# One of eight experts worked out densely while rows are scattered, seven left gathered, and share rows stored in long runs

## The chip, the cores and the metric

The kernel runs on one core of a Trainium2 chip. The metric is the device time of one execution in microseconds (us), the median of several. PE is TensorE, DVE is VectorE, ACT is ScalarE, POOL is GpSimd, SP is SyncE, which here only issues transfers and waits.

## The reference

Two gated residual blocks over x, 16 batches of 128 tokens of width 128. The first is slot attention on a context with three rounds of a gated recurrent unit, the second a mixture of eight experts, of which each token takes two, with a capacity of 640 rows per expert:

```python
x = x + tanh(g_xattn[0]) * slot_attention(layernorm(x), ctx_1024, ...)
x = x + tanh(g_ffn[0])   * moe(layernorm(x), Wg, W_in, W_out)

def moe(x, Wg, W_in, W_out):            # E=8, K=2, F=256, C=640, S=2048
    probs = softmax(x @ Wg); top_vals, top_idx = top_k(probs, 2)
    keep  = place_in_expert < C         # counted over first choices, then second ones
    gates = top_vals * keep / sum
    hid   = gelu(a) * g                 # a, g = split(rows @ W_in[e]), 256 wide each
    out   = hid @ W_out[e]
    y     = sum over both choices of gates * out
```

## The kernel before

**Attention.** The 16 batches go in four groups of four (`GB`), G = 4. Twelve steps (`NS`), three rounds over four groups, run software-pipelined, with every engine's instructions in an order written out by hand and semaphores between engines. The last steps of the groups end one after another, and the routing of a group starts as soon as its state is final.

**Routing.** For group g, `residual(g)` writes x1 (the input of the second block), `moments(g)` its mean and variance, `take_logits` and `pick` or `pick_root` the two chosen experts, `ranks(g)` on PE the place of each token in its expert, `route(g)` the row numbers `dest`, and `rows(g)` on ACT the normalised rows `rows_sb`. POOL then scatters each batch twice (`place`, once for each choice) into `windows` in device memory: 32 indirect transfers, each of 128 rows. `counts()` gives the number of rows of each expert, `gates()` the gate values.

**Experts.** After the last scatter SP reads the window of expert 0 (`read_window`), 640 rows. PE runs 20 matmuls whose result nobody reads (`idle_passes(20)`, started by the semaphore `nearly` that the 29th scatter sets), then transposes the window (`turn_window`, L967), runs six more idle ones, and goes through eight experts in turn: for each, four units of six matmuls on split operands (`unit`, L824 to L826, high and low halves of rows and of W_in), gelu on ACT (L694), a product on DVE (`hid`, L1494), `down` with W_out (L997), the copy `y` on ACT (L682), and five scatters by POOL (L504) into `shares`, two rows for each token. The last expert's rows go into a table of their own, `late`, so that `shares` can be loaded back while the last expert is still at work.

**End.** `load_shares(g)` for the four groups, `add_share` on DVE (L1511) for both rows of each token; then, once the late scatters have landed, `load_late(g)`, a third `add_share`, and `store_out(g)`.

## Time and profile before

| | us |
|---|---|
| median of three runs | 259.45 (259.29 to 260.88) |
| the profiled execution | 261.18 |
| its span, first to last instruction | 259.4 |
| of it from the start to the last group's final residual (L1212) | 145.0 |
| rest of the routing, to the first expert matmul | 145.0 to 172.4 |
| eight experts | 172.4 to 241.7 |
| from there to the end | 241.7 to 259.4 |

The profiled execution takes 1.8 us more than its span. The profile comes from one execution. Its views are: windows (how busy each engine is in a stretch, the clock that TensorE was granted as a share of 2.4 GHz, the load of the DMA engines), the timeline of one engine (start, duration, source line, tiles, and in brackets how long the engine sat idle ahead and who ended that), and the chain of waits that leads back from the last instruction.

### The profile page before, as it was taken

The numbers are of one execution on the slowest core, as the hardware profiler recorded it, in microseconds if no ns is written. First come the engines' busy times: TensorE is split into PE (matmuls) and PEld (weight loads), VectorE is DVE, ScalarE is ACT, GpSimd is POOL, SyncE is SP. The second block draws the span as 40 slices with busy tenths as digits, with TensorE's granted clock in tenths as the row PEclk, the third lists the DMA queues.
The fourth block names the chain that finished last, engine by engine and source line by source line (L and its number), as shares of the span: only waits on it lengthen the run. The fifth ranks groups of instructions, "written<-read, shape, count | busy, mean of one in ns | idle before, by whom it ended". The sixth has DMA issues, their size and how long they took to land.

```text
span 259.4 us, 3831 instructions
## 1 busy us (share of the span) xinstructions
PE 184.6 (71%) x1108; PEld 153.5 (59%) x1108; DVE 163.2 (63%) x526; ACT 116.7 (45%) x355; POOL 144.0 (55%) x157
## 2 busy tenths in 40 slices
PE   2795789999999999987821300978888899396100
PEld 1584678888888887736311300357787889295100
DVE  6769839888889888878466646024533445132595
ACT  4247066877788778281611121044545444243000
POOL 5544993466767777555770667203465557715700
PEclk9999799999999999979575555699999999869655
DMA  6999500000000000000110111223442444101857
GB/s 178 211 386 397 207 0 0 4 0 0 4 1 0 3 0 0 1 23 31 54 52 12 42 44 52 56 80 103 147 117 85 138 134 137 61 8 43 300 175 211
DMA packets 20502, 22.69 MB, mean 87 GB/s; under 512 B 2601, under 2 KB 15237, under 8 KB 20481
## 3 DMA queue, kind: packets, MB, share of 16 engines
q1 hardware_dynamic: 13941, 16.07, 19.5%
q0 software_dynamic: 2304, 4.27, 4.9%
q10 hardware_dynamic: 4236, 2.10, 2.8%
q8 instruction: 9, 0.15, 0.3%
q14 instruction: 12, 0.10, 0.1%
HBM read 11.27 MB, written 11.68 MB: 88 GB/s over the span
## 4 chain that ended last, share of the span: by engine, by line
PE 53%; DVE 12%; issue 12%; DMA 6%; another core or an unknown queue 5%; ACT 5%; POOL 5%; POOLq 1%; SPq 0%; DVEq 0%; ACTq 0%
PE bank L824 7%; PE bank L826 7%; PE bank L825 7%; PE bank L851 5%; PE bank L776 4%; PE bank L997 4%; POOL windows L481 4%; PE updates L811 3%; PE updates L826 2%; PE bank L800 2%; PE bank L790 2%; PE updates L819 2%; DMA x_tok<-in_x_dram 2%; PE bank L967 2%
## 5 line engine op out<-in xcount | busy, mean ns | idle before, releaser
L504 POOL DMA_INDIRECT shares<-y,idx x35 | 34.7, 992 | 39.1 <-ACT y L682 27.5
L481 POOL DMA_INDIRECT windows<-rows_sb,dest x32 | 31.8, 994 | 20.1 <-issue 9.7
L997 PE MATMUL bank<-wout_w,hid 128*128 128x128 f32 x160 | 23.2, 296 | 7.9 <-DVE hid L1494 6.9
L997 PEld LDWEIGHTS bank<-wout_w,hid 128*128 128x128 f32 x160 | 20.9, 207 | 9.9 <-DVE hid L1494 8.4
L1494 DVE TENSOR_TENSOR hid<-act_a,bank 128x384 f32<-128x384 f32 (+1 forms) x16 | 7.8, 488 | 29.6 <-ACT act_a L694 18.5
L448 POOL TENSOR_TENSOR diff<-slotsT,cand 128x512 f32<-128x512 f32 x10 | 12.8, 1282 | 21.4 <-ACT cand L585 21.4
L565 ACT ACTIVATE bank<-bank,nmax,rstd_c 77x128 f32<-77x128 f32 x48 | 19.9, 415 | 1.0 <-DVE nmax L1128 1.0
L1005 PE MATMUL updates<-ones_b 128*128 128x512 bf16 x26 | 8.6, 501 | 12.1 <-issue 12.1
L625 ACT ACTIVATE rows_sb<-x,nmr,rs 128x128 f32<-128x128 f32 x16 | 6.6, 483 | 21.9 <-DVE nmr L1232 14.5
L423 POOL TENSOR_TENSOR state_lo<-slotsT,state_hi 128x512 fp32r<-128x512 f32 x12 | 15.4, 1284 | 0.9
L682 ACT ACTIVATE y<-bank 128x384 f32<-128x384 f32 (+1 forms) x16 | 6.9, 436 | 19.1 <-PE bank L997 11.8
L421 POOL TENSOR_TENSOR state_hi<-slotsT,zeros 128x512 fp32r<-128x512 f32 x12 | 15.4, 1287 | 0.0
L1494 DVE TENSOR_TENSOR hid<-act_a,updates 128x384 f32<-128x384 f32 (+1 forms) x16 | 7.8, 487 | 12.1 <-ACT act_a L694 8.9
L824 PE MATMUL bank<-state_hi,whh_hi 128*128 128x512 f32 x36 | 15.1, 420 | 0.0
L398 POOL TENSOR_TENSOR rs<-ve,neg_half 128x4 f32<-128x4 f32 x6 | 6.2, 1033 | 14.6 <-DVE ve L1052 11.4
L826 PE MATMUL bank<-state_hi,whh_lo 128*128 128x512 f32 x36 | 14.2, 395 | 0.0
L776 PE MATMUL bank<-score_w,slotsT 128*128 128x77 f32 (+1 forms) x96 | 13.4, 285 | 1.2 <-ACT slotsT L551 0.7
L825 PE MATMUL bank<-state_lo,whh_hi 128*128 128x512 f32 x36 | 14.2, 393 | 0.0
L824 PE MATMUL bank<-winT_hi,w_in_hi 128*128 128x384 f32 (+1 forms) x32 | 11.3, 353 | 3.7 <-issue 3.0
L851 PE MATMUL bank<-upd_all,wih_all 128*128 128x512 f32 x18 | 12.7, 864 | 1.4 <-ACT upd_all L592 1.4
L776 PEld LDWEIGHTS bank<-score_w,slotsT 128*128 128x128 f32 x96 | 12.5, 203 | 1.7 <-ACT slotsT L551 0.9
L1005 PEld LDWEIGHTS updates<-ones_b 128*128 128x128 bf16 x26 | 3.1, 123 | 16.8 <-issue 15.7
(213 smaller groups left out, 578.4 us busy)
## 6 DMA issues: line engine op xcount, KB each, us to landing
windows<-blank SPq DMA_DIRECT2D x8, 330.0 KB, 6.7
win<-windows SPq DMA_DIRECT2D x8, 330.0 KB
win_w<-in_L_ffn_W_in_dram SPq DMA_DIRECT2D x8, 256.0 KB
shares<-zeros SPq DMA_DIRECT2D x4, 512.0 KB, 5.9
share_in<-shares SPq DMA_DIRECT2D x4, 512.0 KB, 4.2
x_tok<-in_x_dram ACTq DMA_DIRECT2D x4, 256.0 KB, 5.3
wout_w<-in_L_ffn_W_out_dram SPq DMA_DIRECT2D x8, 128.0 KB
late<-zeros SPq DMA_DIRECT2D x4, 256.0 KB, 5.6
```

Of the source, the lines that this page charges most:

```text
L421: pool.tensor_tensor(hi, state, zeros[:, 0:GN], ALU.add).then_inc(S["hi_ok"], 1)
L423: pool.tensor_tensor(lo, state, hi, ALU.subtract).then_inc(S["split_ok"], 1)
L481: pool.indirect_dma_start(windows, bass.IndirectOffsetOnAxis(dest[:, b, k:k + 1], 0), rows_sb[:, b, :], None, bounds_check=E * WIN - 1, oo ...
L504: pool.indirect_dma_start(rows_to, bass.IndirectOffsetOnAxis(idx[:, e % 2, c:c + 1], 0), y[:, e % 2, c, :], None, bounds_check=last_row, o ...
L565: last = nc.scalar.activation(turn_ps[0:M, j * K:(j + 1) * K], turn_ps[0:M, j * K:(j + 1) * K], ACT.Exp, bias=nmax[:, j:j + 1], scale=rstd ...
L776: last = nc.tensor.matmul(score_ps[:, j * (M + E):j * (M + E) + width], slotsT[:, b, :], score_w[:, b, 0:width], start=True, stop=True)
L824: nc.tensor.matmul(out, w_hi, x_hi, start=start, stop=False)
L825: nc.tensor.matmul(out, w_hi, x_lo, start=False, stop=False)
L826: return nc.tensor.matmul(out, w_lo, x_hi, start=False, stop=stop)
L851: return nc.tensor.matmul(out[:], wih_all[:, c, :], upd_all[:], start=start, stop=True)
L997: last = nc.tensor.matmul(bank[6 + half][:, (c - HALF[half][0]) * D:(c - HALF[half][0] + 1) * D], hid[:, h, f, c * P:(c + 1) * P], wout_w[ ...
L1494: nc.vector.tensor_tensor(hid[:, h, f, c0:c1], act_a[:, u % 2, 0:c1 - c0], bank[2 * (u % 2) + 1][:, 0:c1 - c0], ALU.mult).then_inc(S["hid_ ...
```

## The change

Expert 7 is no longer gathered. All 2048 tokens go through it (`whole_unit`, `whole_down`, `take_whole`) on the normalised rows, and its result is multiplied with `gate_whole`, which is zero where a token did not choose it. This work stands between the routing steps, on every engine. Experts 0 to 6 stay as they were (NE = 7); slot p of the weights holds expert 7 for p = 0 and expert p - 1 for the others. The table `late` is gone: the loads of `shares` wait for all scatters, each token's rows lie so that a partition reads 4 KB in a row for a group, and ACT scales the second row of groups 1 to 3. `first_weights` on POOL makes the low halves of the first two W_in. The core of the diff:

```diff
-            eng.dma_start(share_in[:, g * GB:(g + 1) * GB].rearrange("p b k d -> p b (k d)"),
-                          shares[g * GN * TOPK:(g + 1) * GN * TOPK, :]
-                          .rearrange("(b p k) d -> p b (k d)", p=P, k=TOPK)).then_inc(ld_share[g], 16)
-
-        def load_late(eng, g):
-            eng.dma_start(late_in[:, g * GB:(g + 1) * GB, :], late[g * GN:(g + 1) * GN, :]
-                          .rearrange("(b p) d -> p b d", p=P)).then_inc(ld_late[g], 16)
+            eng.dma_start(share_in[:, g * GB:(g + 1) * GB].rearrange("p b k d -> p (b k d)"),
+                          shares.rearrange("(p b k) d -> p b (k d)", p=P, k=TOPK)[:, g * GB:(g + 1) * GB, :]
+                          .rearrange("p b f -> p (b f)")).then_inc(ld_share[g], 16)
...
+            def load_in(p):
+                sp.dma_start(win_w[:, p % 2, :], W_in[weights_of(p)]).then_inc(S[f"ld_win{p % 2}"], 16)
+
+            def load_out(p):
+                sp.dma_start(wout_w[:, p % 2], W_out[weights_of(p)].rearrange("(c p) h -> p c h", p=P))\
+                    .then_inc(S[f"ld_wout{p % 2}"], 16)
+
+            for p in range(2):
+                load_in(p)
+                load_out(p)
...
-                sp.dma_start(late[g * GN:(g + 1) * GN].rearrange("(p c) d -> p (c d)", p=P), zeros[:, 0:GN])\
-                    .then_inc(S["prefilled"], 16)
+            for p in range(2, 4):
+                sp.wait_ge(S["w_first_ok"], p - 1)
+                load_in(p)
...
+            for e in range(2):
+                read_window(e, e)
+            sp.wait_ge(S["whole_out"], G)
+            load_out(2)
+            for e in range(2, NE):
+                read_window(e, e % 2)
+                if e > 2:
+                    sp.wait_ge(S["w_in_ok"], e - 2)
+                    load_in(e + 1)
                 sp.wait_ge(S["outB_done"], e - 1)
-                sp.dma_start(wout_w[:, h], W_out[e].rearrange("(c p) h -> p c h", p=P))\
-                    .then_inc(S[f"ld_wout{h}"], 16)
+                load_out(e + 1)
...
-            sp.wait_ge(S["shared0"], 16 * CH * (E // 2))
-            sp.wait_ge(S["shared1"], 16 * CH * (E // 2 - 1))
+                sp.wait_ge(S[f"shared{h}"], 16 * CH * ((NE + 1 - h) // 2))
             for g in range(G):
                 load_shares(sp, g)
-            sp.wait_ge(S["late_sent"], 16 * CH)
-            for g in range(0, G, 2):
-                load_late(sp, g)
...
 
+            def first_weights(p):
+
+                pool.wait_ge(S["w_first_hi"], p + 1)
+                pool.tensor_tensor(w_in_lo[:, p, :], win_w[:, p, :], w_in_hi[:, p, :], ALU.subtract)\
+                    .then_inc(S["w_first_ok"], 1)
...
+            for e in range(NE):
                 pool.wait_ge(S["idx_ok"], e + 1)
...
+            def x_hi(g):
+
+                act.wait_ge(S["xT_done"], g + 1)
+                nc.scalar.activation(state_hi[:, g * GB:(g + 1) * GB, :].rearrange("p b k -> p (b k)"),
+                                     bank[4 + g % 2][:], ACT.Copy).then_inc(S["xT_hi_ok"], 1)
+
+            def whole_gelu(u):
+
+                act.wait_ge(S["whole_unit"], u + 1)
+                if u > 1:
+                    act.wait_ge(S["whole_hid"], u - 1)
+                nc.scalar.activation(act_a[:, u % 2, :], whole_ps(u, 0)[:], ACT.Gelu).then_inc(S["whole_gelu"], 1)
+
+            def take_whole(c):
+
+                act.wait_ge(S["whole_out"], c + 1)
+                nc.scalar.activation(state_of(c), whole_out_ps(c)[:], ACT.Copy).then_inc(S["whole_taken"], 1)
+
+            x_hi(0)
+            x_hi(1)
+            first_hi(1)
+            whole_gelu(0)
+            rows(2)
+            whole_gelu(1)
+            whole_gelu(2)
+            x_hi(2)
+            whole_gelu(3)
+            take_whole(0)
+            rows(3)
+            whole_gelu(4)
+            whole_gelu(5)
+            take_whole(1)
+            x_hi(3)
             route_exp()
-
+            take_whole(2)
+            whole_gelu(6)
+            whole_gelu(7)
+            take_whole(3)
...
+            def whole_unit(u):
+
+                c, f = u // FC, u % FC
+                pe.wait_ge(S["xT_ok"], c + 1)
...
+                else:
+                    pe.wait_ge(S["whole_hid"], u - 1)
+                for k in range(2):
+                    cut = slice(k * F + f * P, k * F + (f + 1) * P)
+                    hi, lo = (t[:, c * GB:(c + 1) * GB, :].rearrange("p b k -> p (b k)") for t in (state_hi, state_lo))
+                    last = product(whole_ps(u, k)[:], w_in_hi[:, 0, cut], w_in_lo[:, 0, cut], hi, lo, True, True)
+                last.then_inc(S["whole_unit"], 1)
...
+            def whole_down(c):
+
+                pe.wait_ge(S["ld_wout0"], 16)
+                pe.wait_ge(S["whole_hid"], FC * (c + 1))
...
+                else:
+                    pe.wait_ge(S["whole_taken"], c - 1)
+                for j in range(GB):
+                    for f in range(FC):
+                        last = nc.tensor.matmul(whole_out_ps(c)[:, j * D:(j + 1) * D],
+                                                hid[:, c % 2, f, j * P:(j + 1) * P], wout_w[:, 0, f, :],
+                                                start=(f == 0), stop=(f == FC - 1))
+                last.then_inc(S["whole_out"], 1)
...
+            turn_rows(0)
+            turn_rows(1)
+            whole_unit(0)
             ranks(2)
             logits(3)
             turn_state(s)
+            whole_unit(1)
+            whole_unit(2)
+            turn_rows(2)
+            whole_down(0)
+            whole_unit(3)
             ranks(3)
-
+            whole_unit(4)
             pe.wait_ge(S["before_ok"], G + 1)
-            nc.tensor.matmul(bank[7][:, 0:E], ones_b[:], before[:, G, 0:E], start=True, stop=True)\
+            pe.wait_ge(S["rank_out"], G)
+            nc.tensor.matmul(count_ps, ones_b[:], before[:, G, 0:E], start=True, stop=True)\
                 .then_inc(S["cnt_done"], 1)
-
+            whole_down(1)
+            whole_unit(5)
+            turn_rows(3)
+            whole_down(2)
+            whole_unit(6)
+            whole_unit(7)
+            whole_down(3)
...
+            def whole_hid(u):
+
+                c, f = u // FC, u % FC
+                dve.wait_ge(S["whole_gelu"], u + 1)
+                if c > 1:
+                    dve.wait_ge(S["whole_out"], c - 1)
+                nc.vector.tensor_tensor(hid[:, c % 2, f, 0:GN], act_a[:, u % 2, :], whole_ps(u, 1)[:], ALU.mult)\
+                    .then_inc(S["whole_hid"], 1)
+
+            x_lo(0)
...
+            x_lo(1)
+            whole_hid(0)
             take_logits(3)
             residual(3)
             moments(3)
             pick_root(3)
+            whole_hid(1)
             root(3, 8)
+            x_lo(2)
             root(3, 9)
             shift(3)
             route(3)
+            whole_hid(2)
             counts()
+            whole_hid(3)
+            whole_hid(4)
             gate_args()
-            gates()
+            whole_hid(5)
+            x_lo(3)
+            start_gates()
+            finish_gates()
+            whole_hid(6)
+            whole_hid(7)
...
+                    if 1 <= e <= G:
+                        whole_add(e - 1, u)
+
+            def whole_add(c, j):
+
+                b = c * GB + j
+                if j == 0:
+                    dve.wait_ge(S["gate_ok"], 1)
+                    dve.wait_ge(S["rows_ok"], B)
+                    dve.wait_ge(S["whole_taken"], c + 1)
+                last = nc.vector.scalar_tensor_tensor(x1[:, b, :], slotsT[:, b, :], gate_whole[:, b:b + 1], x1[:, b, :],
+                                                      ALU.mult, ALU.add)
+                if j == GB - 1:
+                    last.then_inc(S["whole_sum"], 1)
...
+            def add_shares(g):
+
+                c = slice(g * GB, (g + 1) * GB)
+                dve.wait_ge(ld_share[g], 16)
+                dve.wait_ge(S["whole_sum"], g + 1)
+                add_share(g, lambda b: share_in[:, b, 0, :], lambda b: gate[:, b, 0:1], S["sum_ok"])
+                dve.wait_ge(S["sum_ok"], g + 1)
+                if g == 0:
+                    add_share(g, lambda b: share_in[:, b, 1, :], lambda b: gate[:, b, 1:2], S["out_ready"])
+                else:
+                    dve.wait_ge(S["scaled"], g)
+                    nc.vector.tensor_tensor(x1[:, c, :], share_in[:, c, 1, :], x1[:, c, :], ALU.add)\
+                        .then_inc(S["out_ready"], 1)
```

**PE after the ranks of the last group.** Before, where `L955` counts, `L1005` are the idle passes and `L967` transposes the first window:

```order
L887 MATMUL bank0<-oh,tri 128x64
L955 MATMUL bank7<-before,ones_b 128x8 [waits before_ok]
L1005 MATMUL updates<-ones_b 128x512 [waits nearly]
L1005 MATMUL updates<-ones_b 128x512 x19
L967 MATMUL bank4<-ident,win 128x128 [waits win_read0]
L967 MATMUL bank4<-ident,win 128x128 x3
```

Now, from the transposes of the last group's rows (`L1025`) on; `L1060` is `whole_down`, `L891` begins a `whole_unit`, `L1093` are the idle passes:

```order
L1025 MATMUL bank5<-ident,rows_sb 128x128 [waits xT_ok,rows_ok]
L1025 MATMUL bank5<-ident,rows_sb 128x128 x3
L1060 MATMUL bank1<-wout_w,hid 128x128 [waits whole_taken,whole_hid,ld_wout0]
L1060 MATMUL bank1<-wout_w,hid 128x128 x7
L891 MATMUL updates<-state_hi,w_in_hi 128x512 [waits whole_hid,w_first_ok,xT_ok]
...
L891 MATMUL bank6<-state_hi,w_in_hi 128x512 [waits whole_hid,w_first_ok,xT_ok]
...
L1060 MATMUL bank0<-wout_w,hid 128x128 [waits whole_taken,whole_hid,ld_wout0]
L1060 MATMUL bank0<-wout_w,hid 128x128 x7
L1093 MATMUL updates<-ones_b 128x512 [waits nearly]
L1093 MATMUL updates<-ones_b 128x512 x19
L1104 MATMUL bank4<-ident,win 128x128 [waits win_read0]
```

Behind the count PE had nothing left but the wait for `nearly`; now the last units and two `whole_down` stand ahead of that wait, and the 20 passes and the first window's transposes behind them.

**SP between the zero fills and the first window read.** Before, then now; `win_w` holds the weights W_in:

```order
L327 DMA shares<-zeros 128x1024
L329 DMA late<-zeros 128x512
L337 TENSOR_LOAD start [waits nearly,scattered,start_ok]
L337 ISA x2
L342 ISA
L342 DMA win<-windows 128x660
```

```order
L342 DMA shares<-zeros 128x1024 x4
L326 DMA win_w<-in_L0_ffn_W_in_dram 128x512 [waits w_first_ok] x2
L353 TENSOR_LOAD start [waits nearly,scattered,start_ok]
L353 ISA x2
L358 ISA
L358 DMA win<-windows 128x660
```

Two weight loads have moved ahead of the window read, and the second of them waits for POOL's second `first_weights`, which POOL runs behind all its scatters.

**DVE at the end of routing.** Before, from the last group's row numbers (`L1324`) on:

```order
L1321 TENSOR_TENSOR dest_f<-brow,rk 128x4
L1322 SCALAR_TENSOR_TENSOR dest_f<-rk,brow 128x4
L1324 TENSOR_TENSOR dest<-dest_f,far 128x8 [waits route_step]
L1329 COPY cnt<-bank7 128x8 [waits cnt_done]
L1330 TENSOR_SCALAR inside<-cnt 128x8 [waits route_step]
L1332 TENSOR_TENSOR start<-first_row,inside 128x8 [waits inside_ok]
L1336 TENSOR_TENSOR earg<-srt 128x128
```

Now, with `L1461` for the same row numbers, `L1596` for the products of the dense expert and `L1588` for the low half of the transposed rows:

```order
L1461 TENSOR_TENSOR dest<-dest_f,far 128x8 [waits route_step]
L1596 TENSOR_TENSOR hid<-act_a,updates 128x512 [waits whole_gelu]
L1466 COPY cnt<-bank0 128x8 [waits cnt_done]
L1467 TENSOR_SCALAR inside<-cnt 128x8 [waits route_step]
L1469 TENSOR_TENSOR start<-first_row,inside 128x8 [waits inside_ok]
L1596 TENSOR_TENSOR hid<-act_a,bank7 128x512 [waits whole_gelu]
L1596 TENSOR_TENSOR hid<-act_a,updates 128x512 [waits whole_out,whole_gelu]
L1473 TENSOR_TENSOR earg<-srt 128x128
L1475 TENSOR_TENSOR earg<-earg,rs1 128x128 [waits rs1_ok,route_step]
L1596 TENSOR_TENSOR hid<-act_a,bank7 128x512 [waits whole_out,whole_gelu]
L1588 TENSOR_TENSOR state_lo<-bank5,state_hi 128x512 [waits xT_hi_ok]
```

Four products and a subtraction have come between the row numbers and the gates, and each of them waits for ACT.

## Rows read from the trace of the kernel before

**Rows 1.** Windows by stage: length, busy us of PE/PEld/DVE/ACT/POOL, PEclk, DMA, GB/s.

```profile
150.00:162.00 12.00, 0.07 (x1) 0.07 (x2) 5.97 (x31) 2.47 (x6) 8.79 (x9) 0.50 0.16 51
...
172.44:180.19 7.75, 6.82 (x49) 6.41 (x50) 3.49 (x8) 3.72 (x9) 0.97 (x1) 1.00 0.25 77
218.53:232.41 13.88, 9.54 (x52) 8.77 (x51) 3.40 (x8) 4.17 (x10) 6.60 (x8) 0.75 0.12 39
...
241.70:259.40 17.70, 0.00 (x0) 0.00 (x0) 13.14 (x48) 0.33 (x1) 3.93 (x4) 0.52 0.76 239
```

**Rows 2.** Timeline of POOL: start, duration, line, idle before and its releaser.

```profile
154.45 0.97 POOL L481 DMA_INDIRECT windows<-rows_sb,dest  x1 [0.93 <-issue]
```

**Rows 3.** Chain that ended last: last scatter to first expert matmul.

```profile
163.44 2.15 DMA windows<-rows_sb,dest
...
166.74 3.03 DMA win<-windows
...
172.44 0.41 PE bank L824
```

**Rows 4.** Windows of 1 us; PE busy first, PEclk third from the right.

```profile
133.00:134.00 1.00, 0.00 (x0) 0.00 (x0) 0.97 (x7) 0.00 (x0) 0.89 (x1) 0.58 0.20 68
166.00:167.00 1.00, 1.00 (x3) 0.30 (x2) 0.00 (x0) 0.00 (x0) 0.00 (x0) 0.50 0.00 0
168.00:169.00 1.00, 1.00 (x5) 0.29 (x3) 0.00 (x0) 0.00 (x0) 0.00 (x0) 1.00 0.70 251
```

**Rows 5.** Timeline of PE: prices at either clock.

```profile
100.05 0.40 PE L826 MATMUL bank<-state_hi,whh_lo 128*128 128x512 f32 x1
100.29 0.39 PE L824 MATMUL bank<-state_hi,whh_hi 128*128 128x512 f32 x1
...
161.93 7.11 PE L1005 MATMUL updates<-ones_b 128*128 128x512 bf16 x20 [12.13 <-issue]
...
230.95 1.71 PE L997 MATMUL bank<-wout_w,hid 128*128 128x128 f32 x8 [0.18 <-DVE hid L1494]
```

**Rows 6.** Timeline of DVE: routing without and with scatters beside it.

```profile
110.56 0.21 DVE L1315 TENSOR_TENSOR prod<-oh,bank 128x64 f32<-128x64 bf16 x1
...
111.40 0.17 DVE L1324 TENSOR_TENSOR dest<-dest_f,far 128x8 int32<-128x8 f32 x1
...
123.63 0.68 DVE L1170 TENSOR_TENSOR diff<-slotsT,cand 128x512 f32<-128x512 f32 x1
...
144.99 0.75 DVE L1212 SCALAR_TENSOR_TENSOR x<-bank,tg,x_tok 128x512 f32<-128x512 f32 x1 [0.69 <-PE bank L800]
...
149.71 0.16 DVE L1271 TENSOR_TENSOR root_t<-root_t,ve 128x4 f32<-128x4 f32 x1
...
153.48 0.17 DVE L1324 TENSOR_TENSOR dest<-dest_f,far 128x8 int32<-128x8 f32 x1 [1.14 <-DVE dest_f L1322]
...
155.52 0.18 DVE L1342 TENSOR_TENSOR to_last<-who,eid 128x32 f32<-128x32 uint32 x1
...
157.08 0.28 DVE L1348 TENSOR_REDUCE behind<-second 128x16 f32<-128x128 f32 x1 [0.41 <-DVE second L1346]
...
161.36 0.17 DVE L1363 TENSOR_TENSOR gate_last<-to_last 128x16 f32<-128x16 f32 x1
```

**Rows 7.** Chain: first and last of five stalls in the expert stage.

```profile
192.97 1.94 another core or an unknown queue
...
235.90 3.26 another core or an unknown queue
```

**Rows 8.** Chain and timeline of the tail.

```profile
245.60 3.62 DMA late<-y,idx
249.24 3.27 DMA late_in<-late
243.19 8.99 DVE L1511 SCALAR_TENSOR_TENSOR x<-share_in,gate,x 128x128 f32<-128x128 f32 x32 [2.80 <-DMA share_in<-shares]
252.54 4.29 DVE L1511 SCALAR_TENSOR_TENSOR x<-late_in,gate_last,x 128x128 f32<-128x128 f32 x16 [0.35 <-DMA late_in<-late]
```

193 lines of the change are left out of this document (109 added, 84 removed).

## The prediction

> **What bounds the kernel now.** I read the windows by stage first, then the timelines of POOL, PE and DVE around the change, and the chain of waits last. The reader is to see four stretches. Up to the last group's residual at 145.0 the attention bounds, and the change hardly touches it. From there to the first expert matmul POOL bounds: between 150 and 162 PE is busy 0.07 us of 12, and POOL 8.8 [rows 1]. The last group's eight scatters start at 154.45 [rows 2], the last one at 163.44, it lands 2.15 later, the window read starts at 166.74 and takes 3.03, and the experts start at 172.44 [rows 3]. Then come eight experts, 172.44 to 241.7, or 8.66 us each, but unevenly: the first takes 7.75 with PE busy for 6.8, the seventh 13.88 [rows 1]. Five stalls, from the 1.94 us at 192.97 to the 3.26 at 235.90, make 13.4 us together [rows 7]; most of them stand before an ACT instruction whose inputs were ready, and I can't name their cause. Last is the tail, bound by landing, loading and adding the late rows.
>
> **The expert that goes: -8.7 us.** One period leaves the stage. An undisturbed one is worth 7.0 (69.3 less 13.4, by eight), the mean 8.66, and 13.88 goes if it is the disturbed one that isn't repeated [rows 1, 7]. I take the mean, as nothing tells whether the stalls follow the number of experts.
>
> **The tail: +2.3 us.** Before, loading and adding the shares (8.99 us of DVE from 243.19) lay beside the last expert's scatters; what counted was the last scatter issued at 245.60, landed 3.62 later, 3.27 for the late rows, 4.29 of adding, and the stores after 256.83 [rows 8]. Now all of `shares` is loaded after the last landing. That landing no longer shares the DMA engines with 2 MB of loads: 2.15, as at the window scatters [rows 3], for 3.62, or -1.5. The first load takes 3.8 (issued at 239.40 before, used at 243.19). DVE then needs 8 adds of 0.28 for group 0, which is 2.25, and for three more groups 4 adds and one 128x512 sum, 1.12 + 0.65 = 1.77 each [rows 6, 8]; ACT's scaling lies beside that. So 3.8 + 2.25 + 5.3 = 11.35 from landing to the last sum, where it was 256.83 - 249.22 = 7.6. Sum +3.75 - 1.5 = +2.3. It is +3.8 if the landing gets no faster, and +1.0 if longer runs bring the first load down to 3.27 and the adds of groups overlap better.
>
> **The dense expert: hidden in POOL's stretch only in part, +10.1 us at the first window.** Its work on PE is 8 units of 6 matmuls of 512 columns. Their spacing at full clock is 0.24 [rows 5], so 1.4 a unit and 2.8 at half; 4 downs of 8 matmuls at 1.71 at half clock [rows 5], so 0.9 at full; 4 times 4 transposes, some 0.5 or 1.0. That is 17 us at full and 33 at half clock, in a stretch of 27 in which PE had nearly nothing to do. By volume it fits. But it is a chain through four engines in an order written by hand, and ranks, row numbers and gates now stand in the same queues. Followed:
>
> Group 2's routing is later by one subtraction (0.68, [rows 6]) or by POOL's new one, which pushes its first scatters; I take 1.0, so the last residual starts at 146.0 for 144.99. From there to `whole_hid(1)` DVE does what took 4.9 before (144.99 to 149.87, [rows 6]): product ready at 151.5. `whole_down(0)`, unit 3 and the ranks are behind it on PE, 0.9 + 1.4 + 0.5 at full clock: 154.4, where ranks ended at 149.3 before. The row numbers took 1.0 without scatters beside them (110.56 to 111.57) and come at 155.5, for 153.65 before [rows 6]. So the last eight scatters start at 156.0 and not 154.45, +1.5 (POOL ran out of work only at 154.5). They cost nothing more, because PE is later still.
>
> PE has meanwhile waited 2.2 us for `whole_hid(2)` at 156.6. Before, after PE had gone idle at 131.2 the granted clock fell to half (0.58 in 133 to 134), and with the idle passes running from 161.93 it was still 0.50, or 1.2 GHz, in 166 to 167 and 1.00, or 2.4 GHz, in 168 to 169 [rows 4, 5]. So I price at half from here: unit 4 to 159.4, the count 0.3, `counts()` 1.4 with scatters beside it, product 3 at 161.8, `whole_down(1)` 163.5, unit 5 166.3, transposes of group 3 167.3, ACT's two copies 168.3, `x_lo(3)` 169.0. Then the gates on DVE: 6.0 before, from 155.52 to 161.53, with waits of 0.4 and more at one step in three [rows 6]; the scatters are over by then, so 4.4. Products 6 and 7 wait in DVE's queue behind the gates: 174.7. Units 6 and 7 lie beside the gates and bring the clock back. `whole_down(3)` to 175.6. Only now does PE come to the wait for `nearly`, long fulfilled, and the 20 idle passes, which were hidden by the window's read, are in the open: 7.11 before, with most of it at half clock [rows 5]; 4.3 all at full clock. The first transposes start at 179.9, for 169.8 before: +10.1. SP's read, held up by the weight load that waits for POOL's subtraction, lands near 174 and is not what is late.
>
> The bounds: with the clock full all the way the same sum gives the transposes at 175.8, +6.0. With half clock before 154 too (+2.7), hindered gates (+1.6) and passes at 7.1 (+2.8) it gives 187, +17. I take the middle sum, since its clock is that of the nearest rows.
>
> The 16 adds of `gate_whole` (0.28 each) stand beside experts in which DVE is busy 3.5 us of 7.75 [rows 1] and cost nothing.
>
> **A rule against the rows.** The 128x512 products and subtractions read one operand from PSUM. Beside scatters, DVE's small dependent steps waited 1.14 before `dest` and 0.41 before a reduction, where the same `dest` had waited for nothing without scatters [rows 6]. The Trainium skill (SBUF — State Buffer, Who interferes with whom) says that a DVE instruction with at most one SBUF input outside the two-port modes does not contend with GpSimd, and that a reduction never does. By that rule the dense steps go unhindered, as the sum above has them; by the reduction's row, 12 of them could cost 0.4 each, 5 us more, which is inside the upper bound.
>
> **The sum.** +10.1 - 8.7 + 2.3 = +3.7: a span of 263.1 for 259.4, 264.9 for the profiled 261.18, and 263.2 for the median of 259.45. I say 263.0.
>
> **Rivals.** *Full clock, no change.* PE's gaps in 150 to 170 may stay too short for the clock to fall. For it speaks that PE has more to do there than ever before; against it the 2 us waits at products 2 and 3. 6.0 - 8.7 + 2.3 = -0.4: 259.0.
> *The stalls go with the expert, faster.* The 13.88 us period is a cluster of stalls around POOL's backlog at 219 to 226 [rows 1]. If the shifted stage has no such cluster, 13.9 goes and not 8.7: 10.1 - 13.9 + 2.3 = -1.5, or 258.0, and 253.9 if the clock is full as well. Against it: smaller stalls stood in three other experts. This is the case on the other side; it decides once the stage gives back more than 12.4 us, or 8.3 with full clock.
> *The dense chain drags the gates and the idle passes far out, much slower.* Half clock throughout and hindered DVE steps: +15 - 8.7 + 2.3 = 268.
> *The change does not hide what it says it hides*: if PE's 20 passes were started late by a chain that ends only after 180, that is the same mechanism as the last, with the same price.
>
> **How the numbers follow.** Main sum 0.42 (262 to 265). Full clock 0.22 (258 to 261). Stalls gone 0.21, a third of it together with full clock (253 to 259). Long chain 0.15 (266 to 271). The range 255.5 to 268.5 leaves one in ten on either side. 1% is 2.6 us, about what a measurement of this kernel can tell from no change: faster 0.17, within 0.33, slower 0.50.
>
> **What would show it.** In the changed kernel's timeline of PE: 20 idle passes that begin after a `whole_down`, not at `nearly`, with no DMA wait before the first transposes; these start near 180. The clock at half in 157 to 168. POOL's last eight scatters from about 156. DVE at the gates until about 173, PE waiting for two products behind them. Seven experts in about 61 us. The first share load on the chain, and 14 us from the last landing to the end. It is wrong if the dense work ends before 170, if the expert stage shrinks by much more than 9 us, or if the loads of `shares` run faster than DVE adds.

## The result and the profile after

Ten executions of the kernel before on the same chips took 260.68 us in the median (257.34 to 262.3), ten of the changed kernel 265.92 (263.68 to 270.64). The ratio is 1.0216 with a 95% interval of 1.0162 to 1.027: slower by 5.6 us, where 3.7 were forecast. The ratios and their intervals leave out executions that took over 1.5% more than the fastest of the same kernel, while the medians hold them all. The time lies in the range given; the forecast was 2.9 us below it. The profiled execution of the changed kernel took 269.0 us, one of its longer ones, with a span of 266.3, against 261.18 and 259.4. Of that difference 2.1 us lie ahead of the first group's residual, and nothing shows that they come from the change: in the thirteen traces of the changed kernel and its variants, whose code up to there is nearly the same, that residual starts between 104.0 and 107.8 us, and in the kernel before at 105.7.

First the same stages as before, by windows (length, busy us of PE/PEld/DVE/ACT/POOL, clock, DMA share, GB/s): last residual to the window's transposes, first expert matmul to the last scatter's issue, and from there to the end.

```profile
148.16:183.94 35.78, 26.98 (x144) 20.60 (x144) 15.94 (x74) 11.65 (x20) 15.80 (x16) 0.88 0.20 58
186.51:249.86 63.35, 49.20 (x338) 46.06 (x338) 27.22 (x69) 25.35 (x60) 33.40 (x35) 0.94 0.27 82
249.86:266.30 16.44, 0.00 (x0) 0.00 (x0) 7.51 (x23) 3.83 (x12) 0.97 (x1) 0.50 0.60 198
```

The same three stretches of the kernel before, cut at the same places:

```profile
144.99:169.81 24.82, 7.73 (x30) 2.96 (x30) 10.74 (x66) 2.47 (x6) 14.53 (x15) 0.55 0.21 61
172.44:245.60 73.16, 56.89 (x387) 53.00 (x387) 28.73 (x70) 29.35 (x70) 38.62 (x39) 0.93 0.35 108
245.60:259.40 13.80, 0.00 (x0) 0.00 (x0) 10.77 (x40) 0.00 (x0) 1.01 (x1) 0.50 0.68 205
```

So +11.0, -9.8 and +2.6 us. With the 2.1 us ahead of the first residual and 1.1 us between the first and the last residual this is the 6.9 us between the spans. PE's busy time in the first stretch went from 7.7 to 27.0 us: the dense work is not hidden in POOL's time, as POOL's own work there (14.5 and 15.8 us) would allow, it is now what is longest. PE's timeline shows the end of it (start, duration, line, operands, count, idle before); it answers to the idle passes in [rows 5].

```profile
160.17 0.61 PE L891 MATMUL updates<-state_hi,w_in_hi 128*128 128x512 f32 x1 [1.92 <-DVE hid L1596]
160.59 0.63 PE L892 MATMUL updates<-state_lo,w_in_hi 128*128 128x512 f32 x1
...
164.30 3.39 PE L1060 MATMUL bank<-wout_w,hid 128*128 128x128 f32 x16 [1.34 <-DVE inside L1467]
...
168.93 0.60 PE L1025 MATMUL bank<-ident,rows_sb 128*128 128x128 f32 x4
170.54 2.02 PE L1060 MATMUL bank<-wout_w,hid 128*128 128x128 f32 x16 [1.02 <-issue]
...
177.76 2.02 PE L1060 MATMUL bank<-wout_w,hid 128*128 128x128 f32 x16 [2.16 <-issue]
179.62 4.48 PE L1093 MATMUL updates<-ones_b 128*128 128x512 bf16 x20
183.94 0.71 PE L1104 MATMUL bank<-ident,win 128*128 128x128 f32 x5
```

The passes stand behind the last `whole_down`, and the transposes follow them with no wait for the window. Two other places were not in the forecast. One is DVE's routing of group 0 beside POOL's new subtraction, with the row of POOL first; `brow` took 0.16 beside no subtraction in group 1.

```profile
111.20 1.27 POOL L477 TENSOR_TENSOR w_in_lo<-win_w,w_in_hi 128x512 fp32r<-128x512 f32 x1
```

```profile
111.26 1.24 DVE L1441 TENSOR_SCALAR brow<-who 128x8 f32<-128x8 uint32 x1
...
124.42 0.16 DVE L1441 TENSOR_SCALAR brow<-who 128x8 f32<-128x8 uint32 x1
```

The other is ACT, in the dense chain and in the experts. It stands idle for 1.5 to 3 us ahead of copies and gelus whose inputs are ready, as in the stalls of [rows 7]; `remote` in the bracket means that the profile names no engine of this core that ended the wait:

```profile
137.39 0.60 ACT L687 ACTIVATE state_hi<-bank 128x512 fp32r<-128x512 f32 x1 [3.02 <-remote]
140.92 0.60 ACT L687 ACTIVATE state_hi<-bank 128x512 fp32r<-128x512 f32 x1 [2.93 <-remote]
...
206.01 0.62 ACT L734 ACTIVATE w_in_hi<-win_w 128x512 fp32r<-128x512 f32 x1
209.08 0.38 ACT L754 ACTIVATE act_a<-updates 128x256 f32<-128x256 f32 x1 [2.44 <-remote]
217.79 0.39 ACT L754 ACTIVATE act_a<-updates 128x256 f32<-128x256 f32 x1 [2.38 <-remote]
```

The second copy's transposes had ended by about 135.2 on PE, the gelu's matmuls at 206.6. The figure in brackets is all idle time, so a part of it can be a wait for an input, as 0.3 us of the first row is.

### The profile page after: what moved, and what is told of

It is laid out like the page before. It is cut to its first block, busy times and chain, and to the rows that moved or that the text cites. A ratio compares the mean times of both kernels' runs of the same rounds, so it can differ in the third digit from the quotient of the medians.

```text
span 266.3 us, 4010 instructions
## 1 busy us (share of the span) xinstructions
PE 201.5 (76%) x1187; PEld 168.8 (63%) x1187; DVE 166.4 (63%) x520; ACT 128.8 (48%) x377; POOL 141.3 (53%) x154
## 3 DMA queue, kind: packets, MB, share of 16 engines
q0 software_dynamic: 2144, 3.76, 4.3%
## 4 chain that ended last, share of the span: by engine, by line
PE 60%; DVE 11%; issue 9%; ACT 8%; another core or an unknown queue 5%; DMA 5%; POOLq 1%; POOL 1%; SPq 0%; DVEq 0%; ACTq 0%
PE bank L891 7%; PE bank L892 7%; PE bank L893 7%; PE bank L1140 4%; PE bank L843 4%; PE bank L1060 4%; PE updates L878 3%; PE bank L918 3%; PE updates L893 2%; DMA share_in<-shares 2%; PE bank L857 2%; PE updates L886 2%; PE updates L891 2%; PE bank L867 2%
## 5 line engine op out<-in xcount | busy, mean ns | idle before, releaser
L1140 PE MATMUL bank<-wout_w,hid 128*128 128x128 f32 x140 | 19.2, 285 | 10.8 <-DVE hid L1662 10.7
L1140 PEld LDWEIGHTS bank<-wout_w,hid 128*128 128x128 f32 x140 | 17.0, 194 | 12.5 <-DVE hid L1662 12.1
L1662 DVE TENSOR_TENSOR hid<-act_a,bank 128x384 f32<-128x384 f32 (+1 forms) x14 | 6.8, 488 | 17.0 <-ACT act_a L754 16.7
L1662 DVE TENSOR_TENSOR hid<-act_a,updates 128x384 f32<-128x384 f32 (+1 forms) x14 | 6.8, 488 | 14.4 <-ACT act_a L754 12.2
L891 PE MATMUL bank<-state_hi,whh_hi 128*128 128x512 f32 x36 | 15.1, 419 | 0.0
L1060 PE MATMUL bank<-wout_w,hid 128*128 128x128 f32 x64 | 9.5, 309 | 6.9 <-issue 5.5
L843 PE MATMUL bank<-score_w,slotsT 128*128 128x77 f32 (+1 forms) x96 | 13.4, 285 | 1.2 <-ACT slotsT L568 0.7
L1060 PEld LDWEIGHTS bank<-wout_w,hid 128*128 128x128 f32 x64 | 8.8, 221 | 7.7 <-issue 7.7
L843 PEld LDWEIGHTS bank<-score_w,slotsT 128*128 128x128 f32 x96 | 12.5, 203 | 1.7 <-ACT slotsT L568 0.9
L754 ACT ACTIVATE act_a<-updates 128x384 f32<-128x384 f32 (+1 forms) x14 | 6.1, 438 | 14.8 <-remote 8.7
L878 PE MATMUL updates<-v_one,probs 78*128 78x129 f32 x96 | 12.8, 275 | 0.0
L742 ACT ACTIVATE y<-bank 128x384 f32<-128x384 f32 (+1 forms) x14 | 6.1, 436 | 13.5 <-PE bank L1140 13.4
```

What stands on the lines that cost most here:

```text
L843: last = nc.tensor.matmul(score_ps[:, j * (M + E):j * (M + E) + width], slotsT[:, b, :], score_w[:, b, 0:width], start=True, stop=True)
L878: last = nc.tensor.matmul(upd_ps(j), probs[:, s % 2, j, :], v_one[:, g * GB + j, :], start=True, stop=True)
L891: nc.tensor.matmul(out, w_hi, x_hi, start=start, stop=False)
L1060: last = nc.tensor.matmul(whole_out_ps(c)[:, j * D:(j + 1) * D], hid[:, c % 2, f, j * P:(j + 1) * P], wout_w[:, 0, f, :], start=(f == 0), ...
L1140: last = nc.tensor.matmul(bank[6 + half][:, (c - HALF[half][0]) * D:(c - HALF[half][0] + 1) * D], hid[:, h, f, c * P:(c + 1) * P], wout_w[ ...
```

## The experiments

Each kernel is the changed kernel with one edit (11 and 12 with several), timed against the kernel before on the same chip. The ratios are to that kernel; the changed kernel's own is 1.0216. Small differences between the ratios of two variants say little: those of runs 4, 7 and 10, whose edits shortened no stretch of the traces, lie between 1.0126 and 1.0196. Most readings below therefore rest on stretches of the traces.

**1. No idle passes.**

```diff
             pe.wait_ge(S["nearly"], 16)
-            idle_passes(20)
             turn_window(0)
             idle_passes(6)
```

> The changed kernel without the 20 idle passes between the last whole_down and the first window's transposes; the six after them stay. Theory (the passes stand in the open): the passes took 4.48 us from 179.62 in the changed kernel and the window had landed before, so first transposes 4.3 earlier, 265.9 - 4.3 = 261.6, or 1.003 of the kernel before. Rival (the window, or the clock, is what is late): SP's read or the copies hold the first expert, or its matmuls fall to half clock without the passes, and 0 to 2 us are won: 264 to 266, 1.013 to 1.02.

Measured: 1.0022 (0.9968 to 1.0076), 262.94 us. The first transposes follow the last down at once, and the experts' matmuls run at 0.18 us apart for 384 columns, full clock, from the first on:

```profile
175.24 2.02 PE L1060 MATMUL bank<-wout_w,hid 128*128 128x128 f32 x16 [1.46 <-issue]
177.10 0.71 PE L1104 MATMUL bank<-ident,win 128*128 128x128 f32 x5
...
179.92 0.33 PE L892 MATMUL bank<-winT_lo,w_in_hi 128*128 128x384 f32 x1
180.09 0.34 PE L893 MATMUL bank<-winT_hi,w_in_lo 128*128 128x384 f32 x1
```

The theory holds: the passes were in the open, and nothing else was waiting behind them. They had nothing to warm either, since the dense work ahead of them keeps PE busy. This alone takes back nearly all that the change cost.

**2. The dense work left out.** The transposes of rows, units, gelus, products, downs and copies are gone, on all engines, with the waits on them (some 30 lines, such as these):

```diff
-            whole_down(1)
-            whole_unit(5)
-            turn_rows(3)
-            whole_down(2)
-            whole_unit(6)
-            whole_unit(7)
-            whole_down(3)
```

> The changed kernel with the dense expert's work left out: no transposes of rows, no units, gelus, products, downs and copies; the seven experts, the weights' early split, the 16 adds with gate_whole and the new tail stay. The output lacks expert 7. Theory (dense work costs 10 at the first window, one expert less gives 8.7, the tail costs 2.3, the weights' split 1): 260.7 - 8.7 + 2.3 + 1.0 = 255.3, or 0.98 of the kernel before, with the first transposes near 171, the passes hidden again, and 61 us for seven experts. Rival (the missing gain is in the stage or the tail and not in the dense work): 259 or more, 0.993 and up.

Measured: 0.9748 (0.9683 to 0.9814), 255.18 us against 261.65. By windows:

```profile
146.10:171.30 25.20, 7.23 (x29) 2.81 (x30) 10.18 (x65) 1.95 (x5) 15.85 (x16) 0.57 0.23 65
173.94:236.51 62.57, 48.84 (x338) 45.81 (x338) 27.13 (x69) 25.71 (x61) 33.46 (x35) 0.94 0.27 83
```

The first stretch is that of the kernel before again, within 0.4 us, where it is 36.7 to 37.4 in the four variants that keep the dense chain as it is (runs 3, 4, 7, 8). One expert less, the new tail and the weights' split give 6.5 us together; the dense work costs 10.6 to 12.2 by this stretch and 12.2 by the ratios.

**3. POOL's subtraction moved into its idle time.**

```diff
             rstd_rows(0)
-            first_weights(0)
...
                 if g == 0:
+                    first_weights(0)
                     rstd_rows(1)
```

> The changed kernel with POOL's subtraction first_weights(0) moved behind the first group's first four scatters, into POOL's idle time. In the changed kernel it ran at 111.20 to 112.47, and DVE's brow beside it took 1.24 us for 0.17. Theory (a small DVE step with one SBUF input was held by the subtraction, on the path): brow 0.17 again, all behind it 1.1 earlier, 264.8, or 1.016. Rival (the time before 130 is the path of the updates on PE, not the routing): 265.9, 1.020, with brow short all the same.

Measured: 1.0146 (1.0084 to 1.0209), 265.43 us. From the first to the second residual there are 12.2 us again, as in the kernel before, where the changed kernel and the nine variants that keep the subtraction in its place have 12.9 to 13.2; runs 11 and 12, which move it as this one does, have 12.2 too. So the second residual comes 1.0 us later, and this is the cause. That it reaches the end is not shown: from the first to the last residual it takes 39.6 us here and 38.8 to 40.3 with the subtraction in its place, and the intervals of the ratios overlap.

**4. Shares in short runs, as before.** `load_shares` and the row numbers in `rows_sb` as in the kernel before, all else changed.

```diff
-                          shares.rearrange("(p b k) d -> p b (k d)", p=P, k=TOPK)[:, g * GB:(g + 1) * GB, :]
-                          .rearrange("p b f -> p (b f)")).then_inc(ld_share[g], 16)
+                          shares[g * GN * TOPK:(g + 1) * GN * TOPK, :]
+                          .rearrange("(b p k) d -> p b (k d)", p=P, k=TOPK)).then_inc(ld_share[g], 16)
```

> The changed kernel with the shares laid out and loaded as before, token by token in 1 KB pieces (two rows of 512 bytes) for 4 KB a partition and group. Theory (DVE's adds bound the tail behind the first load, and the load was 3.8 with short pieces too): within 0.5 us of the changed kernel, 265.9 to 266.4. Rival (long runs are what makes the loads fast enough): each group's load is longer by a third or more, the adds wait, and the tail is 2 to 4 us longer: 268 to 270.

Measured: 1.0126 (1.0079 to 1.0173), 265.22 us. The first load took 3.76 us in the chain of waits, the one of the changed kernel 3.97, and from the first add to the end it is 10.2 us in one and 10.3 in the other:

```profile
249.08 3.76 DMA share_in<-shares
252.83 0.02 issue
252.86 1.15 DVE x L1692 x4
```

In three more traces with long runs (1, 3 and 12) the first load took 3.99 to 4.41. The long runs win nothing that shows. The bytes are the same, and from the first add on DVE works without a gap of more than 0.1 us in both kernels, so its adds are what is late.

**5. PE kept busy in its waits.** Passes into free banks ahead of unit 0, logits(3), unit 4 and each `whole_down`; for example:

```diff
+            warm(8, 5, 2)
             whole_down(0)
             whole_unit(3)
             ranks(3)
+            warm(7, 5, 2)
             whole_unit(4)
```

> The changed kernel with idle passes of 512 columns added where PE waits in the dense chain: 10 before unit 0, 6 before logits(3), 8 before whole_down(0), 7 before unit 4, 5, 3 and 7 before the other three downs, each into a bank that is free. Nothing else moves. Theory (half of the chain's length over the estimate with full clock is the clock): in the changed kernel the clock stood at half in 140 to 151 and in 160.7 to 168; at full, unit 4 costs 1.25 less, whole_down(1) 1.37, logits(3) and unit 1 about 0.9 each: the first transposes 3 to 4.4 us earlier, 261.5 to 263, or 1.0 to 1.006 of the kernel before. Rival (the chain is bound by waits between engines and by ACT, not by PE's speed): PE at full clock and 0 to 1 us won, 265 to 266, 1.013 to 1.02.

Measured: 1.0139 (1.0089 to 1.0188), 263.57 us. The mean clock of the chain was 0.96 of full, and yet last residual to transposes took 36.0 us, where the changed kernel has 35.8 and four variants with the chain untouched 36.7 to 37.4. So between nothing and 1.4 us of the 3 to 4.4 came, and the ratio is in the rival's range.

```profile
144.86:180.83 35.97, 31.19 (x174) 21.11 (x173) 17.43 (x75) 11.73 (x20) 16.38 (x17) 0.96 0.18 57
```

This does not show that the clock is worth so little, for two waits that the changed kernel does not have stand in the chain. PE ended the last ranks at 154.5, but DVE's `prod` behind them began at 156.02, after a wait that the profile puts down to no engine, as in the stalls above. And the chain now reached the gates just as POOL ran its second `first_weights`: their first instruction took 1.50 us, where it took 0.18 in the changed kernel.

```profile
168.03 1.50 DVE L1491 TENSOR_TENSOR to_whole<-who,eid 128x32 f32<-128x32 uint32 x1
168.16 1.31 POOL L477 TENSOR_TENSOR w_in_lo<-win_w,w_in_hi 128x512 fp32r<-128x512 f32 x1
```

The same instruction took 1.46 us in run 1, again with POOL's subtraction beside it. Together the two waits are 2.8 us, about what is missing. What half clock costs the chain stays open; a run with POOL's second subtraction moved away would tell.

**6. Ranks first.**

```diff
+            ranks(3)
             whole_down(0)
             whole_unit(3)
-            ranks(3)
```

> The changed kernel with ranks(3) put ahead of whole_down(0) and unit 3 in PE's queue. Theory of the prediction (later scatters cost nothing, PE's chain is what is late): the last eight scatters start 2 to 3 us earlier against the last residual than in the changed kernel, and the first transposes not at all, because whole_down(3) and the passes are still in front of them; time 265 to 266, 1.013 to 1.02. Rival (the scatters set the window and so the first expert): 2 to 3 us won, 263 to 264.

Measured: 1.0242 (1.0178 to 1.0305), 265.5 us. The transposes did not come earlier: 38.9 us behind the last residual. But the scatters were no earlier either (the last eight start 14.6 us behind it; 12.5 in the changed kernel, 14.5 to 14.7 in runs 4, 7 and 8), so the edit didn't do what it was for, and the price of later scatters was not tested by it. The ranks did end early, 5.0 us behind the last residual for 10.1; the scatters then waited for `rows(3)`, which stands in ACT's queue behind the gelu of unit 3 and the first copy of a down. The third down began 19.8 us behind the last residual, for 22.4 in the changed kernel, so the chain was ahead until a stall of ACT lost it all:

```profile
169.39 0.60 ACT L700 ACTIVATE slotsT<-bank 128x512 f32<-128x512 f32 x1 [4.41 <-remote]
```

**7 and 8. What ACT stalls beside.** In 7 the later loads of W_in are left out, so that the last four experts compute with stale weights; in 8 the scatters of six of the seven experts are left out, with the waits of ACT and DVE on them.

```diff
                 if e > 2:
                     sp.wait_ge(S["w_in_ok"], e - 2)
-                    load_in(e + 1)
```

> The changed kernel without the loads of W_in for the last three experts and the fourth (pass numbers 4 and up): the experts from there on compute with stale weights. It is for the stalls of ACT in the expert stage, 1.5 to 2.5 us ahead of a GELU whose inputs were ready, always within 0.5 us of SP's window read and weight load. Theory A (256 KB of weights in flight, or their issue, holds ACT): no stall over 0.6 us in the experts without a load, and the seven experts take 60.6 less some 7, so 53 to 55 us. Theory B (GpSimd's software scatters beside it) and theory C (neither): stalls stay, 59 to 62 us.

```diff
             for e in range(NE):
+                if e < NE - 1:
+                    continue
                 pool.wait_ge(S["idx_ok"], e + 1)
```

> The changed kernel without GpSimd's scatters of y for the first six experts, and without the waits on them; only the seventh expert's five stay. The output lacks those shares. Theory B (the software scatters are what ACT stalls beside): no stall in the expert stage, seven experts in 50 to 54 us. Theory A (the weight loads): stalls stay at the GELU behind weights_hi, 58 to 61 us. The tail is not touched.

Measured: 7 took 265.34 us, ratio 1.0134 (1.009 to 1.0178), 8 257.31 us, 0.9896 (0.9849 to 0.9943). Without the loads the stall stands where it stood, with no weight load under way:

```profile
206.03 0.38 ACT L753 ACTIVATE act_a<-updates 128x256 f32<-128x256 f32 x1 [2.43 <-remote]
214.04 0.39 ACT L753 ACTIVATE act_a<-updates 128x256 f32<-128x256 f32 x1 [1.69 <-remote]
```

Without the scatters the same gelu follows the weights' copy at once, ACT has no wait put down to `remote` in the stage, and the stage is 10 us shorter (by the ratios, the kernel is 8 us faster). The window reads and weight loads are all there:

```profile
208.63 0.62 ACT L735 ACTIVATE w_in_hi<-win_w 128x512 fp32r<-128x512 f32 x1
209.24 0.39 ACT L753 ACTIVATE act_a<-updates 128x256 f32<-128x256 f32 x1
```

```profile
183.35:236.62 53.27, 47.09 (x338) 44.24 (x338) 26.76 (x69) 25.75 (x60) 3.91 (x4) 0.98 0.23 68
```

So the stalls whose cause the prediction couldn't name go with POOL's scatters and not with the weight loads. GpSimd's computing alone does not bring them: in 42 to 100 us POOL was busy 37.0 of 58 us with tensor instructions, and ACT had no such stall there. By which path a scatter holds ACT (a port, a semaphore, a ring) no run here tells.

```profile
42.00:100.00 58.00, 58.00 (x373) 51.53 (x373) 50.60 (x99) 47.30 (x167) 37.03 (x36) 1.00 0.01 1
```

The Trainium skill (SBUF — State Buffer, Who interferes with whom), which speaks of the engines' SBUF ports there, says that PE and ACT never wait on anyone. Read as a rule for every wait, it would make the stage as long without scatters; measured it is 53.3 us for 63.4, and the measurement decides. Whether the wait is one for a port is not shown.

**9. Window scatters after the dense work.** POOL waits for the dense work ahead of group 1's scatters.

```diff
             for g in range(G):
+                if g == 1:
+                    pool.wait_ge(S["whole_out"], G)
                 place(range(g * GB, g * GB + GB // 2))
```

> The changed kernel in which GpSimd scatters the rows of groups 1 to 3 only when the dense work is done. It costs some 30 us by itself; it is read for one stretch, from the last residual to the last whole_down, which was 29.6, 30.4, 31.2, 29.8, 31.0 and 30.9 us in six traces with the scatters beside it. Theory (ACT stalls beside GpSimd's scatters, 7 to 18 us of it between 125 and the first expert, and the dense chain runs through ACT): no stall of ACT over 0.6 us in the chain, two state_hi copies right behind their transposes, and the stretch 5 us shorter or more, 25 or less. Rival (waits between engines and half clock make its length, the stalls lie beside it): 29 to 31.

Measured: 288.78 us, 1.1123 (1.1032 to 1.1215), and the stretch from the last residual to the last down 24.84 us long, for 29.60 (29.6 to 31.2 in six traces). By windows, the changed kernel ahead, then this one, then its second down:

```profile
148.16:177.76 29.60, 20.81 (x107) 16.75 (x107) 15.94 (x74) 11.05 (x19) 15.80 (x16) 0.85 0.22 65
```

```profile
138.70:163.54 24.84, 18.86 (x107) 15.24 (x107) 15.84 (x74) 11.14 (x19) 0.00 (x0) 0.93 0.00 1
```

```profile
152.43 2.02 PE L1062 MATMUL bank<-wout_w,hid 128*128 128x128 f32 x16 [1.32 <-DVE hid L1598]
```

ACT and DVE are busy for the same 11.1 and 15.9 us and need 4.8 us less for it. But not all is ACT: unit 4 runs 0.23 apart instead of 0.43 and the second down takes 2.02 instead of 3.39, 2.6 us together by the clock; 1.0 is the stall of the fourth `state_hi` copy, and 1.1 lies ahead of the first down. So the theory's numbers held, but it put them all on ACT: the scatters cost the chain 4.8 us or more, and half of that is the clock, which did not fall where PE's waits were shorter. That the shorter waits kept it up is likely and not tested alone. And they cost the attention's end still more: from the second to the last residual it took 21.0 us without them, 25.6 to 27.5 with them, and 27.1 in the kernel before.

**10. The copies on DVE.**

```diff
-                dve.wait_ge(S["xT_hi_ok"], g + 1)
+                dve.wait_ge(S["xT_done"], g + 1)
                 hi, lo = (t[:, g * GB:(g + 1) * GB, :].rearrange("p b k -> p (b k)") for t in (state_hi, state_lo))
+                nc.vector.tensor_copy(hi, bank[4 + g % 2][:]).then_inc(S["xT_hi_ok"], 1)
+                dve.wait_ge(S["xT_hi_ok"], g + 1)
```

> The changed kernel with the four copies x_hi (PSUM to state_hi) on DVE ahead of x_lo instead of on ACT. In six traces the first two of them stood 3 to 5 us and 3 to 3.7 us on ACT with their inputs ready. Theory (ACT's stalls beside scatters hold the chain, DVE has none): unit 0 starts 3 us or more earlier against the third residual, and the first transposes come 1 to 3 us earlier; 263 to 265, 1.01 or less. Rival (DVE stalls as ACT does, or its queue is what is late, for the copies push the routing by 0.7 each): 265.5 to 268.

Measured: 1.0196 (1.0124 to 1.0269), 265.13 us; the transposes 37.3 us behind the last residual. The rival holds. The copies do not run early: the first began 2.9 us behind the third residual and the second only behind the row numbers, at 144.13, and unit 0 started 4.3 us behind that residual, where it is 2.9 to 4.3 with the copies on ACT. And DVE has waits beside scatters as well:

```profile
132.00 0.75 DVE L1345 SCALAR_TENSOR_TENSOR x<-bank,tg,x_tok 128x512 f32<-128x512 f32 x1 [1.65 <-remote]
```

**11 and 12. What the runs point to, together.** No 20 passes, the subtraction in POOL's idle time, and the last group in another order; 11 with the copies of run 10, 12 with them on ACT.

```diff
+            turn_rows(3)
             whole_down(1)
             whole_unit(5)
-            turn_rows(3)
-            whole_down(2)
             whole_unit(6)
+            whole_down(2)
             whole_unit(7)
             whole_down(3)
...
             start_gates()
-            finish_gates()
             whole_hid(6)
             whole_hid(7)
+            finish_gates()
```

> The changed kernel with all that the runs point to: no 20 idle passes (4.5), first_weights(0) in POOL's idle time (1.1), the x_hi copies on DVE, the last group's transposes ahead of whole_down(1), unit 6 ahead of whole_down(2), and finish_gates behind the last two products. Theory: 265.9 - 4.4 - 1.1 - 3 = 257.5, 0.985 to 0.995 of the kernel before, a version that beats both. Rival (the stalls of ACT move to the next instruction, and the gates are late for the first expert): 261 or more, no better than the kernel before.

> The combination once more, with the four x_hi copies back on ACT, the last one ahead of GELU 5. Theory (the copies on DVE won nothing, as DVE's queue was late in their place; the gain of the combination is the passes, the weights' split and the order of the last group): the same time, 0.98 to 0.99 of the kernel before, near 258. Rival (the DVE copies carry part of the gain): 1 to 2 us slower than the first combination, 0.99 to 1.0.

Measured: 0.9836 (0.9709 to 0.9963), 259.09 us, and 0.9928 (0.9879 to 0.9977), 259.87 us. Run 12 is faster than the kernel before by 0.7%, with an interval that leaves out 1, and some 3% faster than the changed one. Run 11's 1.6% rests on two of its six executions, 253.53 and 257.32 us; its median is 0.7% below that of the kernel before, as in 12. The expected 257.5 was too low by 1.6 us; of the 3 us that it put on the copies, run 10 shows none. Whether 11 beats 12 stays open. What the new order of the last group wins is not shown: last residual to transposes took 31.5 and 31.7 us, and 31.2 in run 1, which leaves out the passes alone. The last downs and the transposes of 12:

```profile
169.32 2.02 PE L1060 MATMUL bank<-wout_w,hid 128*128 128x128 f32 x16 [2.85 <-issue]
174.32 2.02 PE L1060 MATMUL bank<-wout_w,hid 128*128 128x128 f32 x16 [1.58 <-issue]
```

## Why the prediction was nearly right, by its steps

The direction and the mechanism were right: an expert saved, a longer tail, and a dense chain whose end puts the 20 passes into the open. The sum was 1.9 us too low, and its terms missed by more than that, in both directions, so that a part of the agreement is luck. The measured column is from the profiled pair, with the range of the variants that keep the part in question.

| term | forecast | measured |
|---|---|---|
| first to last residual | +1.0 | +1.1 (variants: -0.5 to +1.0) |
| last residual to the transposes | +9.1 | +11.0 (+11.8 to +12.6) |
| experts, to the last scatter's issue | -8.7 | -9.8 (-7.4 to -12.1) |
| from there to the end | +2.3 | +2.6 (+2.4 to +3.0) |

**Group 2 later by 1.0: right in size, wrong in place.** It was put on group 2's state subtraction or on POOL's new one. In the profiled pair nothing was lost from the second to the last residual (27.2 for 27.1). The 1.0 us is `brow` beside `first_weights(0)` in group 0, shown by run 3 as far as the second residual. The variants' -0.5 to +1.0 at the last one tells that the size was met by luck. The prediction quoted the rule on it and applied it to the wide DVE steps alone, which indeed took 0.68 as without scatters. The same section of the Trainium skill names `tensor_scalar` among the instructions that can take the port pair that DVE shares with GpSimd, and says that the one that comes first has it for its whole length; `brow` is one, began 0.06 us after POOL's subtraction and ended 0.03 after it. The trace agrees.

**The downs: mis-sized by two.** This is the step that failed: "4 downs of 8 matmuls at 1.71 at half clock, so 0.9 at full". A row's count is of records, and these matmuls leave two each: the row x8 in [rows 5] is the second half of an expert, two tiles by two halves of F, or four instructions in the code. A `whole_down` has eight, stands as x16 and takes 2.02 at full and 3.39 at half clock. Three lie on the chain that sets the end: 1.1 more for `whole_down(0)`, 1.7 for the second and 1.1 for the last, 3.9 us in all. The third (170.54 to 172.56) lies beside `x_lo(3)` and the gates, for which the last products wait.

**What stood against that.** From the last residual, the steps came like this (forecast, measured): `whole_hid(1)` done at +5.5, +5.7; ranks done +8.4, +10.1; unit 4 done +13.4, +14.8; `whole_down(1)` +17.5, +19.5; unit 5 +20.3, +20.9, because the clock was back at full from 167.2; `x_lo(3)` +23.0, +24.4, with a stall of ACT of 1.0; the last product +28.7, +29.5; transposes +33.9, +35.8. The clock was forecast at half in 157 to 168 and was so from about 160.3 to 167.2. POOL's last eight scatters were to start 10.0 us behind the last residual and started 12.5 behind it, at 160.64, because the ranks were late and `rows(3)` stands in ACT's queue behind the gelu of unit 3; as forecast, it cost nothing at the window.

**The gates** took 172.45 to 176.46, 4.0 us for 4.4, unhindered. What was overlooked beside them: two table loads of ACT, 1.28 us each, around the exponential. They put gelu 6 at 175.23 although unit 6 had ended near 174.3; the gates hid that.

**The idle passes in the open**: 4.48 us for 4.3, and the stretch was 4.6 to 6.2 us shorter in run 1. Right.

**The window** was read at 173.30 and so landed past 176, not near 174; it was not what is late, as forecast.

**Full clock as a rival** was priced at 4.1 us less. Run 5 had nearly full clock and won 0 to 1.4, but lost 2.8 to two new waits beside POOL; in run 9 full clock was worth 2.6 in unit 4 and the second down. So the price is neither confirmed nor refuted.

**The expert that goes.** The forecast took the mean of 8.66 as nothing told what the stalls follow. They follow the scatters (run 8), of which every expert has five, so the mean was a better choice than the undisturbed 7.0. The twelve traces with the scatters give 61.1 to 65.8 us to the last scatter's issue for seven experts, 63.0 in the mean, or 10.1 less than in the one trace of the kernel before.

**The tail**: the landing took 2.16 us for 2.15, the first load 3.97 for 3.8, and the adds and stores the rest. The chain of waits shows it, and where DVE's adds begin:

```profile
249.86 2.16 DMA shares<-y,idx
252.02 0.02 issue
252.03 0.33 SPq L294
...
252.88 6.08 DMA share_in<-shares
```

```profile
256.00 3.37 DVE L1692 SCALAR_TENSOR_TENSOR x<-share_in,gate,x 128x128 f32<-128x128 f32 x12 [10.97 <-DMA share_in<-shares]
259.39 0.69 DVE L1707 TENSOR_TENSOR x<-share_in,x 128x512 f32<-128x512 f32 x1
```

These answer to [rows 8]. From the landing to the end it is 14.3 us, forecast 14.

## What to carry to other kernels

Work that is put into the shadow of another engine brings its whole chain with it: ask not whether its volume fits, but at which instruction its queue lets go, and what was hidden behind that instruction until now; warming passes that stand in a queue are such a thing, and here they were superfluous once real work stood ahead of them. Before a row is used as a price, count in the code how many instructions it holds. When a run makes an engine faster and wins nothing, look for what its instructions now collide with before you call the speed worthless. And where ACT stands still with its inputs ready, look for POOL's scatters beside it: here they cost some 10 us of the experts and 6 of the attention's end, more than the whole change did.

## What the runs showed of the hardware that was not expected

- ACT waited 1.0 to 5.4 us ahead of copies and gelus whose inputs were ready, only while GpSimd's indirect transfers ran beside it; seven experts took 53.3 us without these and 61.1 to 65.8 with them.
- DVE has such waits too, fewer: idle for 1.6 to 3.2 us ahead of the third residual in eleven variants, and not in run 9, which has no scatter beside it.
- A DVE `tensor_scalar` over 8 elements a partition took 1.24 us instead of 0.16 when it began just behind a 128x512 subtraction on POOL. A `tensor_tensor` over 32 elements took 1.37 to 1.50 us instead of 0.18 in runs 1, 5 and 11, where POOL's subtraction is recorded as starting 0.02 to 0.13 us behind it.
- 2 MB read back in 4 KB pieces came no sooner than in 1 KB pieces: 3.97 to 4.41 us in four traces and 3.76 in one, to the first 512 KB.
- Nearly the same code, in thirteen traces of the changed kernel and its variants, reached the first residual between 104.0 and 107.8 us. PE's clock differed there: in 27 to 34 us it was at half for 6 us in the changed kernel's trace and for 3 us in that of the kernel before.
